# Two expert stages: an expert's weights loaded in one transfer of 3 MB instead of six paced parts

## The chip, the cores and the metric

The kernel runs on one core of one Trainium2 chip. The metric is the device time of one execution in microseconds. The times of the kernel before are the median of three runs, and one further execution was taken by the hardware profiler.

## The reference

Two batches of 2048 tokens, 256 numbers each in float32, go through four residual layers: a state-space mixer, a feed-forward layer of experts, an attention, and the same layer of experts again (same weights, new input). A layer of experts, cut to what matters:

```python
scores = x @ Wr.T + br                      # 8 experts, each token goes to the best 2
h = x @ Wl1[n] + bl1[n]                     # 256 -> 2 x 512, for each expert n
y = (silu(h[:, :512]) * h[:, 512:]) @ Wl2[n] + bl2[n]   # 512 -> 256
out[token] = sum over its 2 experts of gate * y
```

## The kernel before

All five engines run programs of their own, kept in step by semaphores. The stages follow one another between barriers: mixer, routing, experts (stage f = 0), attention, routing, experts (f = 1).

**Tiles.** The routing sorts the 8192 pairs of token and expert by expert and fills tiles of 128 pairs, each of one expert only. There are 71 slots for tiles in a stage. `EXPERT` holds the expert of each tile, `ENDS` the tile at which each expert ends, `IDX` the token of each pair.

**One tile t in the function `experts`.** GpSimd (POOL) gathers its 128 rows from `xn_dram` by indirect DMA (line 691, into one of four buffers `XG`; it runs five tiles ahead). TensorE (PE) transposes them (line 710), multiplies by the expert's up weights (`pe_up`, lines 723, 726 and 729: high by high, high by low and low by high part, as the weights are kept as two float32r numbers), transposes the hidden tile (line 736) and multiplies by the down weights (`pe_down`, the three lines of `split_matmul`, 245 to 247). ScalarE (ACT) rounds and applies silu; VectorE (DVE) adds biases, gates, takes the low parts, and ends the tile with line 805, which writes the result into one of two buffers `YO[:, p]`, p = t mod 2. GpSimd scatters that buffer with accumulation into DRAM (line 702). PE works ahead: the up-projection of tile t+1 is interleaved with the down-projection of tile t.

**What orders these.** GpSimd runs in program order: gather t+5, then scatter t. A scatter waits until the one before has landed (`scat`). `dve_out` waits before line 805 until the scatter that last read the same `YO` buffer has landed:

```python
need(eng, scat[p], 16 * h + scattered[p])
eng.wait_ge(r["y"], t + 1)
```

**The weights.** In the mixer stage all weights are split into high and low parts and stored in DRAM as `w_split`, 8 experts of 12 pieces of 128 x 512 numbers (3 MB an expert; a row of 512 numbers is 2 KB). `RING` in SBUF has two slots of one expert each, expert n in slot n mod 2. The SP queue fills it: `ring_load(sp, n)` issues the transfers of load n (0 to 7 for the first stage, 8 to 15 for the second), `ring_here` waits until they have landed and raises `weights_here`, for which `pe_up` waits at the first tile of an expert (`eng.wait_ge(weights_here, awaited)`, line 717). Loads 0 and 1 of each stage are issued earlier, without waits between their parts: in the mixer (line 976), before the routing (line 981) and in the attention (line 1016). The other six of a stage are issued by `ring_rest`: it reads from `ENDS` where expert e-2 ends, waits until PE has finished that tile (`R[f]["y"]`), and loads expert e into the slot that came free. In the expert stages SP has nothing else to do, except that in the first it issues the attention's weights at the start (lines 987 to 994).

Below, the functions of the kernel before that the change touches.

Of the kernel before, what the change touches and what calls it, by code (L numbers as in the profile page):

```python
# [22 lines left out]
E, HF = 8, 512  # L23
# [25 lines left out]
def hybrid_block(nc: bass.Bass, u, w_in, conv_w, conv_b, dt_bias, a_log, d_skip, norm_w, w_mix_out,  # L49
# [8 lines left out]
    with ctx:  # L58
# [12 lines left out]
        def sem(name):  # L71
            return ctx.enter_context(nc.semaphore(name))
# [79 lines left out]
        ring_loaded, weights_here = [sem(f"ring_loaded{s}") for s in range(2)], sem("weights_here")  # L152
# [390 lines left out]
            dve.tensor_copy(IDX[:, :], g["EF"]).then_inc(r["idx"], 1)  # L543
            st.clear()

        RING_PARTS = 6

        def ring_load(sp, n, paced=False):

            to, src = in_parts(RING[:, n % 2].bitcast(f32)), w_split[n % E].rearrange("j p n -> p j n")  # L550
            for i in range(RING_PARTS):
                x = slice(2 * i, 2 * i + 2)
                sp.dma_start(to[:, x], src[:, x]).then_inc(ring_loaded[n % 2], 16)
                if paced:
                    sp.wait_ge(ring_loaded[n % 2], 16 * (n // 2 * RING_PARTS + i + 1))

        def ring_here(sp, n):
            sp.wait_ge(ring_loaded[n % 2], 16 * (n // 2 + 1) * RING_PARTS)
            sp.sem_inc(weights_here, 1)  # L559

        def ring_rest(sp, f):

            for e in range(2, E):
                sp.wait_ge(R[f]["y"], sp.value_load(ENDS[0:1, e - 2:e - 1], min_val=1, max_val=SLOTS_T))
                ring_load(sp, f * E + e, paced=True)
                ring_here(sp, f * E + e)

        def load_b2(eng):
# [338 lines left out]
        def _(sp):  # L907
# [49 lines left out]
            for c in range(NC + 3):  # L957
                n = c - 3
                if 0 <= n < UNITS:
                    store_split(n, 0)  # L960
                if n >= 0:
                    store_rows(n)
                if 0 <= n < UNITS:
                    next_raw(n, 0)
                if 1 <= c <= NC:
                    sp.wait_ge(M["sum"], c)
                    if c < NC:
                        load_sum(c)
                    store_sum(c - 1)
                if 0 <= n < UNITS:  # L970
                    store_split(n, 1)
                    next_raw(n, 1)
                if n == UNITS - 1:
                    sp.wait_ge(M["xbc"], 3 * 13)
                    sp.wait_ge(M["xts"], 13)
                    ring_load(sp, 0)
            sp.wait_ge(M["sum_stored"], 16 * NC)
            sp.wait_ge(M["rows_stored"], 16 * NC)
            barrier(sp)
            load_b2(sp)  # L980
            ring_load(sp, 1)
            route_sp(sp, 0)
            ring_here(sp, 0)
            barrier(sp)
            ring_here(sp, 1)
            for s in range(3):
                sp.dma_start(weight(WRAW, s).rearrange("p (k n) -> p k n", k=KD),
# [5 lines left out]
            for s, src in enumerate((ln_w, ln_b)):  # L993
                sp.dma_start(LNWB[:, s], src.rearrange("(k p) -> p k", p=P), allow_slow_non_contiguous=True).then_inc(A["lnwb"], 16)
            ring_rest(sp, 0)
            sp.wait_ge(loaded_b, 32)
            barrier(sp)
# [30 lines left out]
            barrier(sp)  # L1028
            ring_here(sp, E + 1)
            ring_rest(sp, 1)  # L1030
            sp.wait_ge(loaded_b, 48)
            barrier(sp)
# [1170 lines left out]
```

## Time and profile before

| | us |
|---|---|
| median of 3 runs (lowest, highest) | 1825.93 (1825.69, 1828.39) |
| the profiled execution | 1827.88 |
| its span, first to last instruction | 1826.1 |
| first scatters of the two expert stages issued at | 620.2 and 1446.7 |
| last scatters of the two expert stages issued at | 990.7 and 1817.4 |

Times of rows are microseconds from the span's start, unless marked ns. An engine name with a q (SPq, PEq) is the engine's own queue of instructions. "x <- y" in a wait means that x stood still until y. The granted clock of TensorE is a share of full speed.

### The profile page before, as it was taken

Reading aid. Unit: us, or ns where it says so; the run is one execution under the profiler, and the core shown is the slowest. Engines: PE = TensorE matmul, PEld = TensorE weight load, DVE = VectorE, ACT = ScalarE, POOL = GpSimd, SP = SyncE. Lnnn points to the kernel's source line nnn. Section 1 sums busy time; section 2 is a strip of 40 time slices with the busy share of each in tenths; the row PEclk is TensorE's granted clock in tenths of the full one; section 3 lists DMA queues with packets and bytes.
Section 4 is the critical chain, followed back from the end, with each engine's and each line's share of the span. In section 5 each row is a group of like instructions: output and inputs, shape, how many; then the busy total and the mean of one; then the engine's idle time right before and its main releaser. Section 6 shows DMA issues by size and latency. Waiting matters only on the chain. (4 is left out here: it accounts for less than half of the span.)

```text
span 1826.1 us, 35634 instructions
## 1 busy us (share of the span) xinstructions
PE 1614.8 (88%) x9680; PEld 1364.3 (75%) x9681; DVE 1321.7 (72%) x3042; ACT 792.0 (43%) x1648; POOL 742.9 (41%) x845
## 2 busy tenths in 40 slices
PE   2799999999974799999996699999994799999987
PEld 2678788788763688888874588888883688888876
DVE  6368888888877577777764577777777677777765
ACT  2378888888851222222231344544441122222221
POOL 2223644545520455556673212221110355555553
PEclk9999999999985799999998899999996799999998
DMA  4000343344345545453632203110003146463632
GB/s 152 20 10 13 114 146 138 132 153 146 132 156 204 152 107 135 96 141 76 142 69 54 100 24 104 34 34 23 24 29 113 33 85 151 84 157 75 144 67 33
DMA packets 119556, 173.61 MB, mean 95 GB/s; under 512 B 20912, under 2 KB 74416, under 8 KB 119120
## 3 DMA queue, kind: packets, MB, share of 16 engines
q1 hardware_dynamic: 92096, 134.76, 22.5%
q0 software_dynamic: 27408, 38.22, 12.5%
q8 instruction: 25, 0.41, 0.1%
q14 instruction: 27, 0.22, 0.0%
HBM read 111.73 MB, written 61.21 MB: 95 GB/s over the span
## 5 line engine op out<-in xcount | busy, mean ns | idle before, releaser
L769 ACT ACTIVATE HIDDEN_HI<-BK 128x512 fp32r<-128x512 f32 x142 | 85.0, 598 | 541.5 <-PE BK L736 541.5
L723 PE MATMUL BK<-RING,TOKENS_HI 128*128 x568 | 241.7, 425 | 7.8 <-SPq L559 7.8
L726 PE MATMUL BK<-RING,TOKENS_HI 128*128 x568 | 229.4, 404 | 5.5 <-issue 5.5
L729 PE MATMUL BK<-RING,TOKENS_LO 128*128 x568 | 226.3, 398 | 0.0
L245 PE MATMUL BK<-RING,HIDDEN_HI 128*128 x568 | 174.7, 308 | 3.5 <-DVE HIDDEN_LO L849 3.1
L691 POOL DMA_INDIRECT KEEP<-xn_dram,IDC x142 | 147.5, 1039 | 41.7 <-POOL IDC L689 41.7
L689 POOL COPY IDC<-IDX 128x1 int32 (+1 forms) x142 | 102.7, 723 | 147.4 <-DVEq L147 129.9
L246 PE MATMUL BK<-RING,HIDDEN_HI 128*128 x568 | 162.4, 286 | 0.0
L247 PE MATMUL BK<-RING,HIDDEN_LO 128*128 x568 | 160.5, 283 | 0.0
L245 PEld LDWEIGHTS BK<-RING,HIDDEN_HI 128*128 128x128 f32 x568 | 107.0, 188 | 55.2 <-issue 55.0
L1111 DVE SCALAR_TENSOR_TENSOR PHASE<-PHASE 128x256 f32<-128x256 f32 x288 | 125.6, 500 | 28.5 <-ACT PHASE L1459 28.5
L1822 POOL TENSOR_TENSOR KEEP<-KEEP,PHASE 128x512 f32<-128x512 f32 x32 | 40.0, 1251 | 247.7 <-PE BK L2059 246.2
L726 PEld LDWEIGHTS BK<-RING,TOKENS_HI 128*128 128x128 f32 x568 | 109.0, 192 | 29.4 <-issue 16.2
L702 POOL DMA_INDIRECT out<-KEEP,IDC x71 | 113.8, 1603 | 36.9 <-POOL IDC L700 30.5
L702 POOL DMA_INDIRECT acc_dram<-KEEP,IDC x71 | 113.3, 1595 | 33.3 <-POOL IDC L700 32.7
L781 DVE COPY GATE<-KEEP 128x1 f32 x142 | 21.9, 154 | 144.1 <-PE BK L729 143.9
L723 PEld LDWEIGHTS BK<-RING,TOKENS_HI 128*128 128x128 f32 x568 | 108.6, 191 | 23.4 <-issue 8.2
L729 PEld LDWEIGHTS BK<-RING,TOKENS_LO 128*128 128x128 f32 x568 | 108.2, 190 | 23.7
L1772 POOL TENSOR_TENSOR PHASE<-PHASE 128x512 f32<-128x512 f32 x32 | 34.1, 1065 | 220.6 <-ACT PHASE L1505 220.6
L797 DVE SCALAR_TENSOR_TENSOR KEEP<-KEEP,GATE 128x512 f32<-128x512 f32 x142 | 108.9, 767 | 13.3 <-issue 0.4
L786 DVE TENSOR_TENSOR HIDDEN_LO<-BK,HIDDEN_HI 128x512 fp32r<-128x512 f32 x140 | 96.9, 692 | 23.9 <-ACT HIDDEN_HI L769 16.3
L245 PE MATMUL BK<-ATT_W_HI,ATT_X_HI 128*128 128x512 f32 x256 | 104.3, 407 | 9.5 <-POOL ATT_X_LO L1815 9.5
(306 smaller groups left out, 4749.5 us busy)
## 6 DMA issues: line engine op xcount, KB each, us to landing
RING<-w_split SPq DMA_DIRECT2D x96, 512.0 KB, 4.3
X<-in_w SPq DMA_DIRECT2D x24, 512.0 KB, 3.6
w_split<-SPLIT_HI SPq DMA_DIRECT2D x24, 512.0 KB, 3.5
w_split<-SPLIT_LO SPq DMA_DIRECT2D x24, 512.0 KB, 4.4
X<-in_b SPq DMA_DIRECT2D x2, 4096.0 KB, 16.7
X<-in_u SPq DMA_DIRECT2D x2, 2048.0 KB, 12.9
X<-in_u SPq DMA_DIRECT2D x16, 256.0 KB, 2.9
acc_dram<-KEEP SPq DMA_DIRECT2D x16, 256.0 KB, 3.2
```

The lines of the kernel that those rows point to most:

```text
L245: pe.matmul(out, hi, w_hi, start=start, stop=False)
L246: pe.matmul(out, hi, w_lo, start=False, stop=False)
L247: return pe.matmul(out, lo, w_hi, start=False, stop=stop)
L689: st(eng.tensor_copy(IDC[:, b:b + 1], IDX[:, ds(t, 1)]))
L691: eng.indirect_dma_start(out=XG[:, b, :], out_offset=None, in_=xn_dram, in_offset=bass.IndirectOffsetOnAxis(ap=IDC[:, b:b + 1], axis=0)).t ...
L702: eng.indirect_dma_start(out=acc, out_offset=bass.IndirectOffsetOnAxis(ap=IDC[:, AHEAD + p:AHEAD + p + 1], axis=0), in_=YO[:, p, :], in_of ...
L723: eng.matmul(out, XFH[:, p, x], hi, start=k == 0, stop=False)
L726: eng.matmul(out, XFH[:, p, x], lo, start=False, stop=False)
L729: i = eng.matmul(out, XFL[:, p, x], hi, start=False, stop=k == KD - 1)
L786: eng.tensor_tensor(HTL[:, 1 - p], BK[5][:, :], HTH[:, 1 - p].bitcast(f32), ALU.subtract).then_inc(r["ht"], 1)
L797: eng.scalar_tensor_tensor(HB[:, p], HB[:, p], GATE[:, p:p + 1], HA[:, p], ALU.mult, ALU.mult).then_inc(r["gated"], 1)
L1111: ins = dve.scalar_tensor_tensor(ACC[:, m], XB[:, m, :, s:s + P], CW[:, m, s:s + 1], ACC[:, m], ALU.mult, ALU.add)
```

## The change

The six transfers of 512 KB that made up a load become one of 3 MB. `ring_load` loses its parameter `paced` and the waits behind each part; the semaphore `ring_loaded` counts 16 for a load instead of 96. Nothing else is changed; the four loads that were issued without pacing become one transfer as well.

```diff
-        RING_PARTS = 6
-
-        def ring_load(sp, n, paced=False):
+        def ring_load(sp, n):
 
             to, src = in_parts(RING[:, n % 2].bitcast(f32)), w_split[n % E].rearrange("j p n -> p j n")
-            for i in range(RING_PARTS):
-                x = slice(2 * i, 2 * i + 2)
-                sp.dma_start(to[:, x], src[:, x]).then_inc(ring_loaded[n % 2], 16)
-                if paced:
-                    sp.wait_ge(ring_loaded[n % 2], 16 * (n // 2 * RING_PARTS + i + 1))
+            sp.dma_start(to, src).then_inc(ring_loaded[n % 2], 16)
 
         def ring_here(sp, n):
-            sp.wait_ge(ring_loaded[n % 2], 16 * (n // 2 + 1) * RING_PARTS)
+            sp.wait_ge(ring_loaded[n % 2], 16 * (n // 2 + 1))
             sp.sem_inc(weights_here, 1)
...
-                ring_load(sp, f * E + e, paced=True)
+                ring_load(sp, f * E + e)
```

The only engine whose instructions differ is SP. Its program at the end of the second expert stage, before: the last two loads, each a read of `ENDS`, a wait for the tile (`route_y`) ahead of the first part, and five further parts that each wait for the part before.

```order
L564 TENSOR_LOAD ENDS [waits ring_loaded1]
L564 ISA x2
L553 DMA RING<-w_split 128x2x512 [waits route_y]
L553 DMA RING<-w_split 128x2x512 [waits ring_loaded0] x5
L564 TENSOR_LOAD ENDS [waits ring_loaded0]
L564 ISA x2
L553 DMA RING<-w_split 128x2x512 [waits route_y]
L553 DMA RING<-w_split 128x2x512 [waits ring_loaded1] x5
L58 UNCONDITIONAL_BRANCH [waits ring_loaded1,loaded_b,phase_done]
```

The same place now:

```order
L558 TENSOR_LOAD ENDS [waits ring_loaded1]
L558 ISA x2
L549 DMA RING<-w_split 128x12x512 [waits route_y]
L558 TENSOR_LOAD ENDS [waits ring_loaded0]
L558 ISA x2
L549 DMA RING<-w_split 128x12x512 [waits route_y]
L58 UNCONDITIONAL_BRANCH [waits ring_loaded1,loaded_b,phase_done]
```

One transfer of 12 pieces stands for six of 2, behind the same wait for the tile; the wait ahead of the next read of `ENDS` (that of `ring_here`) stays, and the five between the parts are gone.

## Rows read from the trace of the kernel before

**Rows 1.** The page, part 1: busy time, share of the span, instructions.

```profile
PE 1614.8 (88%) x9680; PEld 1364.3 (75%) x9681; DVE 1321.7 (72%) x3042; ACT 792.0 (43%) x1648; POOL 742.9 (41%) x845
```

**Rows 2.** The chain that ended last, 1715 to 1745: start, duration, what.

```profile
1717.19 3.88 DMA RING<-w_split
...
1737.95 4.21 DMA RING<-w_split
```

**Rows 3.** Waits, whole span: who waited for whom, total, times, longest.

```profile
SPq L553 <- DMA RING<-w_split: 222.7, 60, 4.7
...
PE BK L723 <- SPq L559: 7.8, 2, 4.3
```

**Rows 4.** Time line of PE: start, duration, instruction, idle before it and releaser.

```profile
920.14 0.78 PE L723 MATMUL BK<-RING,TOKENS_HI 128*128 x1 [3.50 <-SPq L559]
...
1742.34 0.50 PE L723 MATMUL BK<-RING,TOKENS_HI 128*128 x1 [4.27 <-SPq L559]
```

**Rows 5.** Windows: stretch, busy time of each engine, granted clock, DMA share, GB/s.

```profile
1742.90:1746.30 3.40, 3.40 (x12) 2.82 (x11) 0.83 (x2) 0.45 (x1) 0.40 (x2) 0.51 0.25 34
...
1555.00:1575.90 20.90, 20.73 (x121) 17.01 (x120) 15.11 (x29) 5.67 (x12) 11.98 (x16) 1.00 0.33 51
```

**Rows 6.** Time line of DVE, line 805 (end of a tile), four tiles apart.

```profile
906.53 0.48 DVE L805 SCALAR_TENSOR_TENSOR KEEP<-W,GATE,BK 128x256 f32<-128x256 f32 x1 [0.16 <-PE BK L247]
...
932.59 0.48 DVE L805 SCALAR_TENSOR_TENSOR KEEP<-W,GATE,BK 128x256 f32<-128x256 f32 x1 [0.16 <-PE BK L247]
...
1554.96 0.48 DVE L805 SCALAR_TENSOR_TENSOR KEEP<-W,GATE,BK 128x256 f32<-128x256 f32 x1
...
1575.88 0.48 DVE L805 SCALAR_TENSOR_TENSOR KEEP<-W,GATE,BK 128x256 f32<-128x256 f32 x1
...
1733.26 0.48 DVE L805 SCALAR_TENSOR_TENSOR KEEP<-W,GATE,BK 128x256 f32<-128x256 f32 x1 [0.16 <-PE BK L247]
...
1759.99 0.48 DVE L805 SCALAR_TENSOR_TENSOR KEEP<-W,GATE,BK 128x256 f32<-128x256 f32 x1 [0.15 <-issue]
```

**Rows 7.** Time line of SP: issues of DMAs, merged (x6: six of them).

```profile
598.78 1.40 SPq L987 DMA_DIRECT2D PHASE<-in_w_qkv  x3
...
895.53 20.48 SPq L553 DMA_DIRECT2D RING<-w_split  x6
...
1680.49 0.36 SPq L553 DMA_DIRECT2D RING<-w_split  x1
```

**Rows 8.** Line 553 in 523 to 528: issues, landings; then landings in 1004 to 1008.

```profile
L553 SPq DMA_DIRECT2D RING<-w_split x6: 360/469/781, 523.8 to 526.6; - x6
...
DMA to landing us min/median/max: 3.7/6.2/8.3
...
DMA to landing us min/median/max: 5.8/7.9/10.5
```

**Rows 9.** Landings: line 691, all; line 691, 599 to 604.5; line 702, all.

```profile
DMA to landing us min/median/max: 2.7/2.9/6.5
...
DMA to landing us min/median/max: 6.5/6.5/6.5
...
DMA to landing us min/median/max: 3.6/3.8/5.9
```

**Rows 10.** Time line of GpSimd beside the load issued at 1680.49: scatters and copy.

```profile
1682.15 1.60 POOL L702 DMA_INDIRECT out<-KEEP,IDC  x1 [0.53 <-POOL IDC L700]
...
1687.74 1.60 POOL L702 DMA_INDIRECT out<-KEEP,IDC  x1 [0.54 <-DVE GATE L781]
...
1692.36 0.18 POOL L700 COPY IDC<-IDX 128x1 int32 x1 [1.53 <-DMA out<-KEEP,IDC]
1693.07 1.60 POOL L702 DMA_INDIRECT out<-KEEP,IDC  x1 [0.53 <-DVE GATE L781]
```

**Rows 11.** Time line of DVE, line 805, in the same stretch.

```profile
1691.43 0.48 DVE L805 SCALAR_TENSOR_TENSOR KEEP<-W,GATE,BK 128x256 f32<-128x256 f32 x1 [0.16 <-issue]
1696.46 0.48 DVE L805 SCALAR_TENSOR_TENSOR KEEP<-W,GATE,BK 128x256 f32<-128x256 f32 x1
```

## Prediction

> **What bounds the kernel now.** I read the shares first: TensorE (PE) is busy 88% of 1826.1 us [rows 1], and in the expert stages it has next to no gap, so time is lost only where PE stands still. The view of waits, asked for the weight ring, is the next: the first matmul of a tile's up-projection (line 723) waited twice for the SP queue's line 559, 7.8 us in all, 4.3 the longer [rows 3]. The time line places them: 3.50 us before 920.14 and 4.27 us before 1742.34 [rows 4], one in each expert stage. Last the chain that ended last, which shows what stood behind the second: six loads in a row, the first issued at 1717.19, the sixth landed at 1737.95 + 4.21 = 1742.16 [rows 2]. The reader should not take the 25 us of loads in that chain for the gain: PE computed beside them until 1742.34 - 4.27 = 1738.07 and lacked only the rest.
>
> Why just there: load e starts when expert e-2 has finished, and must be there when expert e-1 has. The two late ones have little room: 1738.07 - 1717.19 = 20.9 us, and in the first stage 920.14 - 3.50 - 895.53 = 21.1 us [rows 2, 4, 7]. The paced load takes 1742.16 - 1717.19 = 25.0.
>
> **What each wait costs.** More than its length, for TensorE comes out of it slow: from 1742.9 to 1746.3 the granted clock is 0.51, that is the lower of its levels, 1.2 GHz; in an undisturbed stretch it is 1.00 (2.4 GHz) [rows 5]. 3.4 us at half speed lose 1.7. So 3.50 + 4.27 + 2 x 1.7 = 11.2 us. A second way needs no clock: line 805, which ends a tile on DVE, over four tiles. Undisturbed it takes 1575.88 - 1554.96 = 20.92 us; around the waits 932.59 - 906.53 = 26.06 and 1759.99 - 1733.26 = 26.73 [rows 6]. The excess is 5.14 + 5.81 = 10.95 us. I take this, as it contains whatever else went with the wait.
>
> **How long the new load takes.** Two stretches of this trace already hold the whole load without waits between its parts. Line 553 issued six parts from 523.8 to 526.6, and the slowest landing is 8.3 us: all there by 526.6 + 8.3 = 534.9, 11.1 us after the first issue; in the other stretch, beside loads of the attention's tokens, the slowest landing is 10.5, which with the same spread of issues (2.8) makes 13.3 [rows 8]. One transfer of the same bytes in the same pieces of 2 KB I put at 11, between 8.3 (the slowest single part) and 13.3. From 1717.19 that is 1728.2, ten microseconds before PE asks, and even 13.3 leaves 7. Both waits go entirely.
>
> **What is removed at no gain.** The 60 waits of the queue on its own parts (222.7 us [rows 3]) hold nobody but SP, which has no other work in an expert stage; of the twelve paced loads ten had landed before PE asked, so only two waits appear in the list. Five fewer issues in each of the four loads that were already unpaced free SP for about 3 us each (523.8 to 526.6 [rows 8]); behind them SP waits for computation anyway. Without that cover it would be up to 4 x 3 us of earlier issues, in our favour; I take 0.
>
> **What it adds.** For some 9 us the load takes the DMA engines without the pauses in which a scatter or gather found them free. Only transfers of the GpSimd queue can suffer. A gather runs five tiles ahead (some 26 us at 20.92 / 4 = 5.2 a tile), so 3 or 4 us of delay stay hidden. The scatter is what is late next: there are two slots, and DVE's line 805 for tile t+2 waits until the scatter of tile t has landed; GpSimd, in order, also holds the next scatter, and the gather behind that, until then. Behind a waiting DVE stand the next tile's bias and gate operations, on which PE waits.
>
> Its slack, at the load whose first part is issued at 1680.49 [rows 7]: the scatter of 1682.15 must be down by 1691.43, when line 805 two tiles on starts, so it may take 9.3 us [rows 10, 11]. Alone it takes 3.8, the slowest of all 5.9, beside parts [rows 9]. Under a long burst no scatter is seen; the nearest row is the gathers that ran beside the attention weights, of which three loads of 1 MB leave in one go at 598.78 with two more behind [rows 7]: 6.5 us against 2.9, 3.6 more [rows 9]. So a scatter beside the burst: 3.8 + 3.6 = 7.4, between 5.9 and 9.3 or more (rivals). It lands at 1689.6, 1.9 before it is needed. The next leaves 0.7 after that (the copy at 1692.36 starts as the landing ends, the scatter follows at 1693.07), at 1690.3 instead of 1687.74; by then the burst is nearly over, so it lands near 1694.1, 2.3 before 1696.46. GpSimd is 2.6 us late for one or two tiles and nobody waits. Cost taken: 0.
>
> The Trainium skill (DMA: Bandwidth & Descriptors, "Queues, rings and completion order") says that each DMA engine takes turns between the queues that have work for it, a packet at a time. The trace agrees as far as it goes: the gathers of 599.5 to 604.0 landed 6.5 us after their issue, not at the end of the burst. By that rule a scatter is slowed and not shut out, the sum stays as it is, and the first rival below would fall.
>
> **Sum.** 0 - 10.95 us. The profiled execution took 1827.88 us (span 1826.1); less 10.95 it is 1816.9. It lies 1.95 above the median of the runs, 1825.93, so the median to expect is 1825.93 - 10.95 = 1815.0 us.
>
> **Rivals.**
> *The scatter is shut out (slower).* Place: the two slots of the scatter, at each of the 12 loads in the expert stages. If it lands L after its issue, DVE stands still for L - 9.3, and if PE follows in full the cost is 12 x (L - 9.3). At L = 10.2 it eats the gain; between 9.9 and 10.5 the change stays within 0.2% (about 3.7 us, what a measurement of this kernel can tell from no change). Held until the load is down, 11.1 us after 1680.49, L would be 9.4; if it starts only then, 9.4 + 3.8 = 13.2. At the middle, L = 11.7, the stall is 2.4 us a load: 1815.0 + 29 = 1844 us. For it: a part of 512 KB alone already took scatters from 3.8 to 5.9. Against it: the gathers' 6.5 in the midst of 5 MB. Chance 0.08 for slower, 0.05 for the band of no change.
> *One large transfer is slow, so the change doesn't do what it says.* It would have to take over 21 us; at 25 the waits are as now and the time is 1826. Against it: the unpaced parts' 11.1 and 13.3. Chance 0.03.
> *Another wait takes the place of the one removed.* At 1738.07 PE also needs tokens, split and free banks; these were long done in every other tile, but the queue of tiles refilled during the wait. If 2 us of each wait return there, or the scatter's lateness costs 0.4 us a load, half the gain is left: 1820. Chance 0.06, still faster.
> *The forecast*, both waits gone and nothing in their place: 0.78.
>
> **Numbers.** Faster by over 0.2% holds the forecast and the rival at 1820: 0.84; I keep 0.82, as the latter reaches into the band. Within 0.2%: 0.05 + 0.03 + 0.02 = 0.10. Slower: 0.08. The forecast's own range is 1812 to 1818: 3 us down for one of the four unpaced issues, should something wait for it after all, and 3 up, as the runs of one kernel spread by 2.7. The one that should hold it 8 times in 10 goes up to the case of half the gain and to the edge of the band: 1812 to 1823.
>
> **What would show it.** Right: line 723 no longer waits for line 559; the 12 loads land 9 to 14 us after their issue; four tiles around the end of the short expert take 20.9 us on line 805 in both stages, with the granted clock at 1.00; scatters beside a load take 6 to 9.3 us at most, and line 805 never waits for one. Wrong: a landing over 21 us; line 805 or PE's line 736 waiting on a scatter some microseconds after each load; tiles over 5.7 us in groups of two at each load; or a new wait of PE for its gathered rows.

## The result and the profile after

The change makes the kernel a little faster, by much less than forecast. The median of five runs is 1821.68 us (1817.60 to 1822.62), against 1825.93 (1825.05 to 1828.39) for the kernel before on the same chip: a ratio of 0.9974, interval 0.9963 to 0.9984, or 4.3 us. A second set on another chip gave 1821.62 against 1828.07, ratio 0.9967 (0.9954 to 0.9980). The forecast was 1815.0, that is 10.95 us.

The profiled execution took 1822.62 us, its span is 1820.8. Lines stand four to six lower in the changed kernel: the ring's transfer is line 549 (was 553) and its wait 553 (559); scatter 696 (702) and the copy of its indices 694 (700); the up-projection 717, 720 and 723 (723, 726, 729), the transpose of the hidden tile 730 (736); the gating on VectorE 791 (797), the end of a tile 799 (805). The shares hardly move against [rows 1]:

```profile
PE 1613.4 (89%) x9680; PEld 1363.2 (75%) x9681; DVE 1326.7 (73%) x3042; ACT 792.3 (44%) x1648; POOL 754.5 (41%) x845
```

GpSimd (POOL) is 11.6 us busier and VectorE (DVE) 5.0, with the same counts of instructions as before. That is the first hint: some of their instructions take longer.

The waits of TensorE, beside [rows 3] (total, times, longest). In place of the row on line 559 two small new ones stand, and no wait for the SP queue is left:

```profile
PE BK L730 <- DVE KEEP L791: 1.7, 3, 1.0
...
PE BK L720 <- DVE KEEP L799: 1.3, 1, 1.3
```

The loads, beside [rows 8], all sixteen of them:

```profile
L549 SPq DMA_DIRECT2D RING<-w_split x16: 359/360/472, 524.6 to 1717.8; - x16
...
DMA to landing us min/median/max: 11.4/12.6/14.4
```

The scatters, beside the last row of [rows 9]. Their slowest went from 5.9 to 8.7 us:

```profile
DMA to landing us min/median/max: 3.6/3.8/8.7
```

The waits of VectorE from 1440 to 1820. This one had no counterpart before, and it is the wait that the prediction said would not come:

```profile
DVE KEEP L799 <- DMA out<-KEEP,IDC: 3.6, 4, 2.8
```

The end of a tile on VectorE, around the two places of [rows 6]:

```profile
909.07 0.48 DVE L799 SCALAR_TENSOR_TENSOR KEEP<-W,GATE,BK 128x256 f32<-128x256 f32 x1 [0.16 <-PE BK L247]
...
924.93 0.48 DVE L799 SCALAR_TENSOR_TENSOR KEEP<-W,GATE,BK 128x256 f32<-128x256 f32 x1
932.07 0.47 DVE L799 SCALAR_TENSOR_TENSOR KEEP<-W,GATE,BK 128x256 f32<-128x256 f32 x1
...
1733.88 0.48 DVE L799 SCALAR_TENSOR_TENSOR KEEP<-W,GATE,BK 128x256 f32<-128x256 f32 x1 [0.16 <-PE BK L247]
...
1754.81 0.48 DVE L799 SCALAR_TENSOR_TENSOR KEEP<-W,GATE,BK 128x256 f32<-128x256 f32 x1 [0.16 <-PE BK L247]
```

In the second stage four tiles take 1754.81 - 1733.88 = 20.93 us, undisturbed, against 26.73: all of that wait is gone. In the first they take 932.07 - 909.07 = 23.00 against 26.06, and the last of the four alone takes 932.07 - 924.93 = 7.14. So some 2 us are missing there though TensorE waits for no weights.

A measure that the experiments below use too is the length of an expert stage, from the end of its first tile on VectorE to the end of its 71st. In the changed kernel the first stage goes from 621.26 to 987.84, 366.6 us; the other lengths are taken from the same two instructions of each trace. In pieces, in us:

| | tiles 0 to 52 | 52 to 60 | 60 to 70 | first stage | tiles 0 to 30 | 30 to 50 | 50 to 60 | 60 to 70 | second stage |
|---|---|---|---|---|---|---|---|---|---|
| before | 271.4 | 47.1 | 50.9 | 369.4 | 156.7 | 104.8 | 57.8 | 51.3 | 370.6 |
| after | 271.8 | 44.3 | 50.5 | 366.6 | 156.9 | 106.5 | 52.1 | 50.8 | 366.1 |
| three paced parts (below) | 271.6 | 42.0 | 50.9 | 364.6 | 156.7 | 104.5 | 52.1 | 50.6 | 363.8 |

Two pieces of the changed kernel stand out against the third row: tiles 52 to 60 of the first stage (2.3 us more) and tiles 30 to 50 of the second (2.0 more). The rest of the document is on these. The two stages together are 7.3 us shorter than before. The span shows 5.3, since the first stage begins 2.1 us later in this execution; over all profiled executions that start lies between 619.1 and 622.4 whatever the loads look like, so I take it for scatter of executions; merging the early loads alone, below, leaves the time as it was.

### The profile page after: what moved, and what is told of

It is laid out like the page before. It is cut to its first block and busy times, and to the rows that moved or that the text cites. A ratio compares the mean times of both kernels' runs of the same rounds, so it can differ in the third digit from the quotient of the medians.

```text
span 1820.8 us, 35554 instructions
## 1 busy us (share of the span) xinstructions
PE 1613.4 (89%) x9680; PEld 1363.2 (75%) x9681; DVE 1326.7 (73%) x3042; ACT 792.3 (44%) x1648; POOL 754.5 (41%) x845
## 3 DMA queue, kind: packets, MB, share of 16 engines
q0 software_dynamic: 27408, 38.22, 12.6%
## 5 line engine op out<-in xcount | busy, mean ns | idle before, releaser
L683 POOL COPY IDC<-IDX 128x1 int32 (+1 forms) x142 | 108.8, 766 | 145.5 <-DVEq L147 132.0
L696 POOL DMA_INDIRECT out<-KEEP,IDC x71 | 117.9, 1661 | 36.0 <-POOL IDC L694 34.4
L791 DVE SCALAR_TENSOR_TENSOR KEEP<-KEEP,GATE 128x512 f32<-128x512 f32 x142 | 115.3, 812 | 13.3 <-issue 0.4
## 6 DMA issues: line engine op xcount, KB each, us to landing
RING<-w_split SPq DMA_DIRECT2D x16, 3072.0 KB, 12.6
X<-in_u SPq DMA_DIRECT2D x2, 2048.0 KB, 12.6
```

Source lines behind the costliest of these rows:

```text
L683: st(eng.tensor_copy(IDC[:, b:b + 1], IDX[:, ds(t, 1)]))
L696: eng.indirect_dma_start(out=acc, out_offset=bass.IndirectOffsetOnAxis(ap=IDC[:, AHEAD + p:AHEAD + p + 1], axis=0), in_=YO[:, p, :], in_of ...
L791: eng.scalar_tensor_tensor(HB[:, p], HB[:, p], GATE[:, p:p + 1], HA[:, p], ALU.mult, ALU.mult).then_inc(r["gated"], 1)
```

## Where the missing microseconds are

**The second stage: the lateness of one load meets the next.** The time line of GpSimd, scatters and the copies of their indices, with the loads issued at 1585.41 and 1616.44:

```profile
1587.06 1.61 POOL L696 DMA_INDIRECT out<-KEEP,IDC  x1 [0.53 <-POOL IDC L694]
1595.03 0.64 POOL L694 COPY IDC<-IDX 128x1 int32 x1 [4.88 <-DMA out<-KEEP,IDC]
1595.95 1.61 POOL L696 DMA_INDIRECT out<-KEEP,IDC  x1 [0.28 <-POOL IDC L694]
...
1600.66 2.09 POOL L696 DMA_INDIRECT out<-KEEP,IDC  x1 [0.53 <-POOL IDC L694]
...
1605.83 1.98 POOL L696 DMA_INDIRECT out<-KEEP,IDC  x1 [0.54 <-POOL IDC L694]
...
1610.90 2.03 POOL L696 DMA_INDIRECT out<-KEEP,IDC  x1 [0.53 <-POOL IDC L694]
...
1616.10 1.90 POOL L696 DMA_INDIRECT out<-KEEP,IDC  x1 [0.53 <-POOL IDC L694]
1624.98 0.18 POOL L694 COPY IDC<-IDX 128x1 int32 x1 [5.50 <-DMA out<-KEEP,IDC]
```

VectorE in the same stretch, the gating (791) and the end of a tile (799):

```profile
1610.70 0.75 DVE L791 SCALAR_TENSOR_TENSOR KEEP<-KEEP,GATE 128x512 f32<-128x512 f32 x1
1611.52 0.48 DVE L799 SCALAR_TENSOR_TENSOR KEEP<-W,GATE,BK 128x256 f32<-128x256 f32 x1
...
1616.64 0.48 DVE L799 SCALAR_TENSOR_TENSOR KEEP<-W,GATE,BK 128x256 f32<-128x256 f32 x1
...
1624.97 0.48 DVE L799 SCALAR_TENSOR_TENSOR KEEP<-W,GATE,BK 128x256 f32<-128x256 f32 x1 [2.82 <-DMA out<-KEEP,IDC]
```

The scatter of 1587.06 goes out beside a load and is down when the copy starts, at 1595.03: 8.0 us at most. That alone stops nobody. But GpSimd does not get back on time. The next scatters follow each other at 4.71, 5.17, 5.07 and 5.20 us, about the length of a tile, so the delay stays: the scatter of 1616.10 belongs to the tile that VectorE ended at 1611.52 + 0.48, 4.1 us earlier. Then the next load takes the DMA engines at 1616.44, this scatter is the slowest of all (8.7 us to its landing), and line 799, two tiles on, stands still for 2.82 us until 1624.97. A single late scatter fits into the two slots; one that was already 4 us late does not.

Why the delay stays can be read from the lengths of the scatters' instructions. At 4 us of delay they start while VectorE is in its gating. In the whole trace of the changed kernel 20 scatters start 0.14 to 0.52 us into a gating of 0.75 us, and all 20 end 2.22 to 2.23 us after that gating began, so they take 1.72 to 2.09 us; of the others none takes more than 1.63. In the kernel before, and with three or four paced parts, no scatter starts inside a gating. In the changed kernel the distance from one late scatter to the next is 5.07 us (median) behind such an instruction and 4.68 behind one of 1.6.

**The first stage: a late GpSimd meets other work.** From tile 54 on GpSimd also splits the attention's weights, one instruction of line 878 a tile. In the same tiles the gating on VectorE takes longer. First its time line in the changed kernel, then GpSimd's:

```profile
924.06 0.75 DVE L791 SCALAR_TENSOR_TENSOR KEEP<-KEEP,GATE 128x512 f32<-128x512 f32 x1
929.18 2.97 DVE L791 SCALAR_TENSOR_TENSOR KEEP<-KEEP,GATE 128x512 f32<-128x512 f32 x1
935.67 1.77 DVE L791 SCALAR_TENSOR_TENSOR KEEP<-KEEP,GATE 128x512 f32<-128x512 f32 x1
```

```profile
928.67 1.61 POOL L696 DMA_INDIRECT acc_dram<-KEEP,IDC  x1 [0.28 <-POOL IDC L694]
929.73 1.86 POOL L878 TENSOR_TENSOR ATT_W_LO<-PHASE,ATT_W_HI 128x512 fp32r<-128x512 f32 x1
930.97 1.21 POOL L683 COPY IDC<-IDX 128x1 int32<-128x1 int32 x1
```

The gating goes from 0.75 to 2.97 us, 2.2 more, in the tile that takes 7.14. That it stands in this tile and not four tiles earlier is a matter of place: in tiles 54 to 57 GpSimd is 4.1 to 4.2 us behind and the split starts after the gating is over; at the scatter of 928.67 it is 3.3 behind (the tile ended at 924.93 + 0.48), and there the two overlap. The gating reads two buffers of SBUF and runs while GpSimd reads SBUF for the split. Over the same stretch of 900 to 975 (count, shortest, median and longest in ns), before, after, and in two experiments:

```profile
L797 DVE SCALAR_TENSOR_TENSOR KEEP<-KEEP,GATE x14: 751/752/1839, 900.5 to 973.5; 128x512 f32<-128x512 f32 x14
```

```profile
L791 DVE SCALAR_TENSOR_TENSOR KEEP<-KEEP,GATE x14: 750/1462/2973, 903.0 to 972.8; 128x512 f32<-128x512 f32 x14
```

With only the last load in one transfer:

```profile
L801 DVE SCALAR_TENSOR_TENSOR KEEP<-KEEP,GATE x14: 752/1661/3209, 901.6 to 971.7; 128x512 f32<-128x512 f32 x14
```

With three paced parts:

```profile
L801 DVE SCALAR_TENSOR_TENSOR KEEP<-KEEP,GATE x14: 751/752/753, 902.8 to 970.8; 128x512 f32<-128x512 f32 x14
```

The split is the same in all four; what differs is when in the tile GpSimd comes to it. Where it is on time (the last row) the two never meet. No run left the split out, so that the two slow each other is read from where the slow gatings stand in these traces and in those of the experiments. Before, two of the fourteen were slow (the longest 1.84), and then TensorE's wait for the weights stopped the tiles and let GpSimd catch up. The change took that pause away together with the wait. In the second stage, which has no split, the gating never takes longer than 0.77 us.

The Trainium skill (SBUF — State Buffer, "Who interferes with whom") says that a VectorE instruction with two inputs in SBUF and a GpSimd instruction that reads SBUF exclude each other, one waiting until the other is done, rather than sharing. The trace agrees in kind, as 0.75 becomes 2.97 and not a few per cent more. Its length is not explained so: the two one after the other are 0.75 + 1.86 = 2.61 us, and which of the two was held can't be read from the trace, since GpSimd's own rows overlap each other.

## The experiments

**Only the last load of each stage in one transfer.** The two waits of [rows 3] belong to these loads; the early ones keep their six unpaced parts, the other five their six paced ones.

```diff
-        RING_PARTS = 6
+        PARTS = lambda n: 1 if n % E == E - 1 else 6
+
+        def landed(n):
+            return 16 * sum(PARTS(m) for m in range(n % 2, n + 1, 2))
...
-            for i in range(RING_PARTS):
-                x = slice(2 * i, 2 * i + 2)
+            size = 12 // PARTS(n)
+            for i in range(PARTS(n)):
+                x = slice(size * i, size * i + size)
                 sp.dma_start(to[:, x], src[:, x]).then_inc(ring_loaded[n % 2], 16)
                 if paced:
-                    sp.wait_ge(ring_loaded[n % 2], 16 * (n // 2 * RING_PARTS + i + 1))
+                    sp.wait_ge(ring_loaded[n % 2], landed(n) - 16 * (PARTS(n) - 1 - i))
...
-            sp.wait_ge(ring_loaded[n % 2], 16 * (n // 2 + 1) * RING_PARTS)
+            sp.wait_ge(ring_loaded[n % 2], landed(n))
```

> One transfer of 3 MB only for the last load of each expert stage (the two on which PE waited); all other loads in six parts as before. Theory A (the missing 6.7 us went into the expert stages: the scatter beside a burst lands late, GpSimd falls behind, and DVE waits for the scatter or for GpSimd): the second stage gets its 5.8 us in full, as no other burst is there, the first gets 5.1 less about 2 lost beside the weight split, which this load still precedes; together 9 to 11 faster, 1815 to 1817. Theory B (the loss lies outside the expert stages, in the four early loads that were merged too): the same 11, 1815. Theory C (the sum of 10.95 was wrong: other waits take the place of the one removed): 4 to 5 faster as with the change, about 1821.

Measured: 1820.21 us (1817.37 to 1820.39) against 1828.18, ratio 0.9955 (0.9942 to 0.9969), about 8 us. The second stage is 364.5 us, 6.1 shorter, so there the wait's 5.81 came back whole. The first is 366.7, only 2.7 shorter of 5.14: one burst is enough for the meeting with the split (3.21 us in the row above). About 8 us lies under the 9 to 11 expected and over the 4 to 5 of theory C. By their stages the two last loads alone gain more than all sixteen (8.8 against 7.3 us); the ratios, 0.9955 and 0.9974 or 0.9967, have overlapping intervals. So the others seem to cost something, which the next run tries by itself.

**Only the others of the twelve in one transfer.** Same edit, with the loads 2 to 6 of each stage in one transfer and the last in six paced parts.

```diff
+        PARTS = lambda n: 1 if 2 <= n % E < E - 1 else 6
```

> The reverse of the run with one transfer for the last load alone: loads 2 to 6 of each stage in one transfer, the last in six paced parts, so that both waits of PE stay and the bursts' price stands alone. Theory A: the second stage loses about 2 us at the load that follows 31 us after another (tiles 32 to 36), the first little, as no burst comes shortly before the weight split; 1 to 3 us slower than before, 1.0005 to 1.0016. Theory C (the price is not the bursts', the waits were worth less): as before, 1.000.

Measured: 1830.28 us (1825.38 to 1831.90) against 1825.64, ratio 1.0022 (1.0010 to 1.0033): 4.0 us slower, the price of ten bursts by themselves, and a little more than the 1 to 3 expected. The waits of TensorE for the last load are still there, and VectorE has new ones for scatters:

```profile
PE BK L727 <- SPq L563: 7.6, 2, 4.1
```

```profile
DVE KEEP L809 <- DMA acc_dram<-KEEP,IDC: 4.2, 3, 2.3
DVE KEEP L809 <- DMA out<-KEEP,IDC: 3.5, 3, 1.7
```

In the profiled execution the price does not stand where I had put it: the first stage is 372.7 us, 3.3 longer, of which 2.6 in tiles 0 to 52, and the second 371.1, only 0.4 longer, though its tiles 30 to 50 take 106.2, nearly as long as in the changed kernel. So the bursts' price is shown by the times, and its split between the stages is not.

The two ratios add up to the change: (1 - 0.9955) - (1.0022 - 1) = 0.0023, beside 0.0026 and 0.0033 measured for it.

**Only the four early loads in one transfer**, by the same edit.

```diff
+        PARTS = lambda n: 1 if n % E < 2 else 6
```

> One transfer only for the four loads that were never paced (mixer, ahead of the routing, attention); the paced ones stay as before. Theory A: no change, 1826 within 2 us, and the stretch from the first load to the first scatter as before. Theory B (merging the early loads costs 2 us ahead of the first expert stage): 1828, with those 2 us between the first load's issue and the first scatter.

Measured: 1828.25 us against 1828.18, ratio 1.0000 (0.9991 to 1.0009). The fewer issues of the early loads are worth nothing, and cost nothing.

**Six parts, without the waits between them.**

```diff
-                ring_load(sp, f * E + e, paced=True)
+                ring_load(sp, f * E + e)
```

> The six parts are kept and only the waits between them are gone. Theory A: what matters is that no pause is left, so the same as the change: 1820 to 1823, scatters beside a load at 7 to 9 us, one DVE stall of about 3 us in the second expert stage. Rival D (one large transfer is what crowds the scatter out, six queued ones would let it in): scatters under 6.5, no stall, 1816 or less.

Measured: 1820.95 us against 1828.18, ratio 0.9958 (0.9944 to 0.9971). Stages 366.2 and 366.1, the gating's longest 3.01 us, VectorE's waits for scatters 2.8 us: the same picture as with one transfer. It is the missing pauses that matter, not the form of the transfer.

**The change with four buffers for the results of tiles**, so that VectorE may run two tiles further ahead of the scatters (its first turns of the loop are written out for that).

```diff
-        YO = ftake(2 * D).rearrange("p (b n) -> p b n", b=2)
+        YO = ftake(4 * D).rearrange("p (b n) -> p b n", b=4)
...
-                need(eng, scat[p], 16 * h + scattered[p])
+                need(eng, scat[p], 16 * (h - 1) + scattered[p])
```

> The changed kernel with four result buffers YO instead of two, so that DVE's end of a tile waits for the scatter of four tiles before. Theory A: the only stall on a scatter, about 2 us net in the second stage, goes: that stage comes to 364 us from 366.1, while the first stays at 366 to 367 (its loss is GpSimd working beside DVE); 1.5 to 2.5 us faster than the change. Rival (lateness of the scatters costs nothing): as the change.

Measured: 1821.87 us (1817.57 to 1824.00) against 1828.07, ratio 0.9962 (0.9950 to 0.9975), no different from the change. Yet the stall is cured where it was: the scatters' slowest landing is still 8.8, VectorE waits

```profile
DVE KEEP L799 <- DMA out<-KEEP,IDC: 0.3, 2, 0.2
```

in the second stage, which takes 364.1 us instead of 366.1. That shows the stall there to be the scatter's. The first stage takes 365.7 by its tiles, but GpSimd is so late at its end that the last scatter lands 10.1 us after the last tile, where it was 5.4 before, and the barrier waits for it. A buffer does not make GpSimd faster; in the first stage it only moves the place of the wait.

**The change with the weight split four tiles later.**

```diff
-            looped = SLOTS_T // 2 - 2 - 6 * splits
+            looped = SLOTS_T // 2 - 2 - 4 * splits
```

> The changed kernel, with the twelve pieces of attention-weight split on ACT and GpSimd four tiles later in the first expert stage (tiles 58 to 69 instead of 54 to 65), when GpSimd has had time to catch up after the last burst. Theory A (GpSimd, 4 us late after the burst and with the split to do, works beside DVE's line 791 and makes it last up to 3 us): line 791 stays under 1.9 us, the first stage is 1 to 2 us shorter, 1819 to 1821. Rival E (the slow instructions of DVE have another cause, such as the burst itself): they stay where they were, 1821.7.

Measured: 1823.13 us (1819.09 to 1827.20) against 1828.18, ratio 0.9977 (0.9968 to 0.9986), no better than the change. The gating still has a slow one at the first tile in which the split meets a late GpSimd (2.63 us) and 1.2 to 1.8 in those behind. Four tiles are not enough for GpSimd to get back on time: it was still 2.9 us late when the split began. As the first slow gating is that of tile 60 with and without the shift, this run does not tell the split from another cause; the next one does more for that.

**The change with the split spread, one piece in two tiles from tile 46 on.**

```diff
-            looped = SLOTS_T // 2 - 2 - 6 * splits
+            looped = SLOTS_T // 2 - (12 if splits else 2)
...
-                    if splits and h < looped + 6:
-                        weight_part(2 * (h - looped) + p)
+                    if splits and p == 0:
+                        weight_part(h - looped)
```

> The changed kernel with the twelve pieces of the weight split at one in two tiles (tiles 46 to 69) instead of one in each of twelve tiles. Theory A (with a piece in every tile a late GpSimd has no slack to catch up, and runs beside DVE's line 791 for good: 5.28 us a tile): with slack every other tile it catches up, line 791 is slow in a few tiles only, the first stage comes to 364 to 365 us from 366.5. Rival E (bursts slow DVE by themselves): line 791 stays slow in as many tiles and the stage as long.

Measured: 1821.48 us (1820.00 to 1822.90) against 1828.07, ratio 0.9968 (0.9955 to 0.9981), no better either. Only four gatings are slow now instead of eight, those of tiles 52, 54, 60 and 62; the gating of an odd tile, beside which no split runs, is never slow. That speaks for the split, and not the loads, as what slows it. But there are two long ones, 25 and 31 us after the issue of a load (860.3 and 897.5):

```profile
885.68 2.78 DVE L791 SCALAR_TENSOR_TENSOR KEEP<-KEEP,GATE 128x512 f32<-128x512 f32 x1
...
928.71 2.80 DVE L791 SCALAR_TENSOR_TENSOR KEEP<-KEEP,GATE 128x512 f32<-128x512 f32 x1
```

Against three paced parts tiles 0 to 52 and 52 to 60 are 1.0 and 1.1 us longer here, so two first meetings of about 1 us each stand in place of one of about 2. The slower ones behind a first meeting cost little: in the changed kernel tiles 60 to 70 take no longer than before (50.5 and 50.9 in the table).

**The change once more**, for its spread.

> The change itself once more, beside the other three, as their anchor. The four profiles so far that have bursts in both stages or in the last loads alone hold the two expert stages at 731 to 733 us together, against 740 before; outside them the span moves by 2 to 3 us from execution to execution. Theory A: the effect is that of the stages, 7 us, 0.996. Rival F (the first timing, 4.3 us, was the effect): 0.9974.

Measured: 1821.62 us, ratio 0.9967 (0.9954 to 0.9980). Its profiled execution is slower than the first (1825.20 us), its first stage 368.4, with three waits of VectorE for scatters there (4.0 us) that the first profile does not have. Whether a late scatter just meets its slot differs between executions of one program; so the price of the bursts by the profiles lies between 3.7 us (10.95 - 7.3) and 5.0 (10.95 less the 6.0 that these two stages gain).

**Three parts of 1 MB, paced**, by the edit of the first experiment. The pauses are back, but fewer, so that the load is still there before the weights are needed.

```diff
+        PARTS = lambda n: 3
```

> Three parts of 1 MB per load, paced as before. From the rows of before (six parts in 25 us, one in 12 to 14) a load of about 17 to 19 us, under the 20.9 that PE leaves: both waits go. Theory A: the pauses let scatters through, they land by 6.5 to 7, GpSimd catches up in part, the second stage loses nothing (364 to 365 us); the first still meets the weight split with a late GpSimd and keeps 1 to 2 us of loss. 8 to 10 us faster than before. Theory C (other waits return whatever the load does): 4 to 5.

Measured: 1815.57 us (1813.99 to 1817.24) against 1828.07, ratio 0.9933 (0.9921 to 0.9946), 12.2 us. TensorE waits for no weights, VectorE for no scatter; the slowest scatter takes 6.5 us, and the parts:

```profile
DMA to landing us min/median/max: 5.0/5.5/12.7
```

Three parts at the median are 16.5 us, which fits into the 20.9 that the prediction worked out. The stages are 364.6 and 363.8, that is 4.8 and 6.9 shorter: 11.7 us, the sum of the two waits and a little more. That is over the 8 to 10 expected, as the first stage lost nothing beside the split.

**Four parts of 768 KB, paced**, likewise.

```diff
+        PARTS = lambda n: 4
```

> Four paced parts of 768 KB. Load about 19 us (four of 4.8), still under 20.9. Theory A: both waits go, scatters as with six parts, 11 to 12.5 us faster, as with three parts or a little better. Should the load take over 20.9, the waits return by the excess.

Measured: 1814.98 us (1813.68 to 1816.31) against 1825.64, ratio 0.9942 (0.9929 to 0.9955), 10.7 us. The slowest scatter is 4.7 us. Of the versions here these two are the fastest, and they beat the change as well.

**Two parts of 1.5 MB, paced**, likewise.

```diff
+        PARTS = lambda n: 2
```

> Two paced parts of 1.5 MB. Load some 15 us (two of about 7.5), under the 20.9 that PE leaves. Theory A: one pause per load lets a scatter through; scatters land by 7, the second stage does not stall on them (364 us); GpSimd is 2 to 4 us late at the weight split and line 791 may still collide once; 8 to 11 us faster than before, between one part and three. Theory C: 4 to 5.

Measured: 1835.01 us (1831.24 to 1838.10) against 1825.64, ratio 1.0046 (1.0031 to 1.0062). This is 9 us slower than before, where I had expected it faster: between one part and three lies the worst of all. VectorE's waits for scatters say how:

```profile
DVE KEEP L809 <- DMA acc_dram<-KEEP,IDC: 15.3, 12, 4.2
DVE KEEP L809 <- DMA out<-KEEP,IDC: 13.3, 8, 3.5
```

And GpSimd, beside the load whose parts go out at 703.90 and 713.33:

```profile
706.79 1.60 POOL L706 DMA_INDIRECT acc_dram<-KEEP,IDC  x1 [0.50 <-POOL IDC L704]
713.66 0.18 POOL L704 COPY IDC<-IDX 128x1 int32 x1 [3.27 <-DMA acc_dram<-KEEP,IDC]
714.35 2.09 POOL L706 DMA_INDIRECT acc_dram<-KEEP,IDC  x1 [0.50 <-POOL IDC L704]
721.16 0.18 POOL L704 COPY IDC<-IDX 128x1 int32 x1 [3.25 <-DMA acc_dram<-KEEP,IDC]
```

The load is spread over two scatters, and each part is still large enough to slow one: 713.66 - 706.79 = 6.9 us and 721.16 - 714.35 = 6.8. One burst slows one scatter, to 8 or so, and is over when the next starts. Two slow ones in a row put GpSimd late by more than the two slots hold. That is read from the rows of this run; no further run tried it. No wait of TensorE for weights is left here either, so the 9 us are 11 gained and some 20 lost. The gating is not what is lost: its longest in the first stage is 0.82 us, as GpSimd is 4.8 to 8.3 us late at tiles 54 to 63 and its split falls clear of it.

## Why the prediction was wrong

**What bounds the kernel, and what each wait costs: right.** Three and four paced parts, in which nothing took the waits' place, gain 12.2 and 10.7 us; the sum said 10.95. The prediction's mechanism for the gain is shown. One thing in the 5.14 of the first stage was not the wait: the tile ahead of it, which ended at 912.99, already took 5.99 us, some 0.9 too long, with the slow gating of 1.84 beside it; three and four parts removed that too.

**How long the new load takes: right, with a size a little off.** 11.4 to 14.4 us, median 12.6, against 11 (8.3 to 13.3); the longest lies over the upper bound, at no cost, as there was room for 20.9. Both waits of TensorE for line 559 went, and the granted clock over both places, 903.76 to 930.00 and 1733.00 to 1756.00, is 1.00.

**What is removed at no gain: right.** The early loads gave a ratio of 1.0000.

**A scatter beside a burst: right.** 7.2 to 8.7 us against 7.4, inside the bounds of 5.9 and 9.3. It is slowed and not shut out, so the first rival fell. The estimate was better than its footing: the 6.5 us of [rows 9] is the landing of one gather alone, the one issued at 599.54, and not of the four of 599.5 to 604.0 as the prediction read it; the trace has no landing for the other three. The rule of turns from the Trainium skill (DMA: Bandwidth & Descriptors, "Queues, rings and completion order") leads to the same, and the trace agrees: a scatter issued 1.7 us behind a load, at 1587.06, was down after 8.0 at most, before the load's 12.6 were over.

**"GpSimd is 2.6 us late for one or two tiles and nobody waits. Cost taken: 0": this step failed.** It is about 4 us late, and for five tiles and more. The prediction let it catch up at once. But after a late scatter the chain of GpSimd is landing, copy, scatter: 3.8 us and 0.7 at best, against some 5.2 of a tile, which wins back little more than half a microsecond in a tile; and with 4 us of delay the scatter's instruction falls into the gating and takes 1.9 to 2.1 us instead of 1.6, so that next to nothing is won back (5.17, 5.07 and 5.20 us from scatter to scatter). Where it takes 1.60, as from 881.78 to 900.31 in the first stage of the changed kernel, the lateness shrinks by some 0.5 us a tile, from 4.0 to 1.6 in four, one of them a long tile. Two things then go wrong that looking at one load alone does not show: the lateness meets the next load 31 us on (about 2 us in the second stage), and GpSimd's split runs beside the gating instead of clear of it (about 2 us in the first). Together some 4 us, or 5 in another execution, of the 10.95. By the medians 6.7 us are missing in the first set of runs and 4.5 in the second. What the first lacks beyond these 4 or 5 is not explained; in its profiled execution some 2 us of it stand ahead of the first stage.

**The rivals.** "Another wait takes the place of the one removed", with the scatter's lateness at 0.4 us a load and 1820 us, is what came in kind; it was given 0.06. That its price is so near is luck, as no such share is lost at each load: about 2 us stand at each of two places. A sign of it was there to be read before: at the end of the first stage, with the split, GpSimd was falling behind (the scatter of 920.13 went out 1.9 us after its tile had ended), and the wait that was removed is where it caught up (0.5 us at the next). The forecast's own range, 1812 to 1818, missed; the wider one, to 1823, held the time at its slow end.

## What to carry to other kernels

When a transfer is freed of its pauses, don't ask only whether the next small transfer still fits its slack once. Ask how much the engine behind it wins back in a period: if that is near nothing, every delay is kept until the next one is added. Of a wait that is removed, list who else used it to catch up. And choose the size of the parts from two sides, small enough that a small transfer between them is barely slowed, and few enough that the whole is in time: here three or four; one part gained about half as much, and two were slower than the six of before.

## What the runs showed of the hardware

The cost against the size of the parts is not monotonic: ratios of 0.9974, 1.0046, 0.9933 and 0.9942 for one, two, three and four parts. The median landing of a part is 12.6, 7.9, 5.5 and 5.0 us, so a whole load takes longer with each step (some 12.6, 16, 16.5 and 20 us), and yet two parts are the worst.

The instruction that issues a scatter on GpSimd takes 1.6 us alone and 1.7 to 2.1 when it starts 0.14 to 0.52 us into a gating on VectorE (1610.90 beside 1610.70, above). Its end then lies 2.22 to 2.23 us behind the gating's start whenever it began, as if it could go on only once the 0.75 us of the gating were over. That is read from 20 rows of one trace; no run moved the gating away to try it.
